# Attention with transposed exponentials and a row for the maximum, and expert weights split in eight pieces

## The edit

Scores are made as before to find the row maximum, now for two heads at a time in one two-bank tile (`score`, `row_max`). The negated maxima of four heads are written to a spare row position of each head, transposed (`turn_max`) and merged with q in the unused upper 16 rows of each head's strip of 32 (`with_max`). A second set of matmuls makes the scores again, transposed, keys on the partitions (`exponent`): the second of its two passes multiplies keys whose spare row is one (`k_one`, made by GpSimd in `ones`) with these queries, and so subtracts the maximum. Their exponentials go straight to `probT`, 128x1024 in one instruction, so the transposes of heads and their copies are gone. The matmuls of scores of one pair and of exponents of the pair three before alternate, each head in its own strip of 32 rows. Output of heads is evacuated by eight heads instead of four. GpSimd's split runs in eight pieces of 128x256 for each of its two instructions. ps_s and ps_e are single, of two banks each; before, ps_s, ps_pt and ps_p were double, of one bank.

```diff
+    LATE = 3
+    PIECES = 8
+    PIECE = KD * F // PIECES
...
-        ps_s = [psum(f"ps_s{i}") for i in range(2)]
-        ps_pt = [psum(f"ps_pt{i}") for i in range(2)]
-        ps_p = [psum(f"ps_p{i}") for i in range(2)]
-        ps_o, ps_f = psum("ps_o"), psum("ps_f")
+        ps_s, ps_e = psum("ps_s", 2), psum("ps_e", 2)
+        ps_p, ps_n, ps_o, ps_f = psum("ps_p"), psum("ps_n"), psum("ps_o"), psum("ps_f")
...
-                pool.tensor_copy(parts[i][:, 0], raw[i][:]).then_inc(hi_done[i], 1)
-                wait_apart(pool, started, hi_done[i], ONE + e + 1)
-                pool.tensor_tensor(parts[i][:, 1], raw[i][:], parts[i][:, 0].bitcast(F32), ALU.subtract)\
-                    .then_inc(split_done[i], 1)
+                for c in range(PIECES):
+                    piece = slice(PIECE * c, PIECE * c + PIECE)
+                    pool.tensor_copy(parts[i][:, 0, piece], raw[i][:, piece]).then_inc(hi_done[i], 1)
+                wait_apart(pool, started, hi_done[i], ONE + PIECES * (e + 1))
+                for c in range(PIECES):
+                    piece = slice(PIECE * c, PIECE * c + PIECE)
+                    ins = pool.tensor_tensor(parts[i][:, 1, piece], raw[i][:, piece], parts[i][:, 0, piece].bitcast(F32),
+                                             ALU.subtract)
+                ins.then_inc(split_done[i], 1)
+
+            def ones(b, p, i):
+                wait_apart(pool, started, k_split, ONE + BANKS * b + i + 1)
+                half = slice(HC // BANKS * i, HC // BANKS * (i + 1))
+                pool.tensor_scalar(k_one[p][:, half, :], k_lo[p][:, half, :].bitcast(F32), high_rows[:], max_row[:],
+                                   ALU.mult, ALU.add).then_inc(k_one_done, 1)
...
+            def exponent(p, s, i, n):
+                c, rows = place(s, i)
+                t, part = divmod(n, 2)
+                key, query = ((k_hi[p], q[p]), (k_one[p], q_max))[part]
+                return pe.matmul(ps_e[:, 512 * i + T * t:512 * i + T * t + T], key[rows, c, P * t:P * t + P],
+                                 query[rows, c, :], start=(part == 0), stop=(part == 1))
...
+            def pairs(b, p, s):
+                before = None if is_first(b) and s < LATE else (b, p, s - LATE) if s >= LATE else (b - 1, 1 - p, s - LATE + PAIRS)
+                wait_scores(b, s)
+                if before:
+                    wait_exponents(before[0], before[2])
+                for n in range(2 * ST):
+                    for i in range(2):
+                        last_s = score(p, s, i, n)
+                        if n == 2 * ST - 1 and i == 1:
+                            last_s.then_inc(s_done, 1)
+                        if before:
+                            last_e = exponent(before[1], before[2], i, n)
+                if before:
+                    last_e.then_inc(e_done, 1)
...
-            def turn_probs(b, h):
-
-                pe.wait_ge(exp_done, ONE + ST * (HEADS * b + h + 1))
-                pe.wait_ge(pt_evac[h % 2], ONE + HEADS // 2 * b + h // 2)
-                for j in range(ST):
-                    for i in range(ST):
-                        last = pe.transpose(ps_pt[h % 2][:, T * j + P * i:T * j + P * i + P],
-                                            prob[h % 2][:, i, P * j:P * j + P], ident)
-                last.then_inc(pt_done, 1)
+            def turn_max(b, u):
+                pe.wait_ge(max_done, ONE + PAIRS * b + 2 * u + 2)
+                pe.wait_ge(q_max_done, ONE + QUADS * b + u)
+                for i in range(ST):
+                    last = pe.transpose(ps_n[:, P * i:P * i + P], nmax[u % 2][:, i].rearrange("p h e -> p (h e)"), ident)
+                last.then_inc(nt_done, 1)
...
+            def row_max(b, s):
+                dve.wait_ge(s_done, ONE + PAIRS * b + s + 1)
+                m = 2 * (s % 2)
+                dve.tensor_reduce(nmax[s // 2 % 2][:, :, m:m + 2, DH].rearrange("p i h -> p h i"),
+                                  ps_s[:].rearrange("p (h i j) -> p h i j", h=2, i=ST), AX.X, ALU.max,
+                                  negate=True).then_inc(max_done, 1)
+
+            def with_max(b, p, u):
+                dve.wait_ge(nt_done, ONE + QUADS * b + u + 1)
+                dve.scalar_tensor_tensor(out=q_max[:, u, :], in0=q[p][:, u, :].bitcast(F32), scalar=high_rows[:],
+                                         in1=ps_n[:, 0:T], op0=ALU.mult, op1=ALU.add).then_inc(q_max_done, 1)
...
+            def exponentials(b, s):
+                act.wait_ge(e_done, ONE + PAIRS * b + s + 1)
+                if s % 2 == 0 and not (is_first(b) and s < 4):
+                    act.wait_ge(pv_done, ONE + QUADS * b + s // 2 - 1)
+                act.activation(probT[s % 4][:].rearrange("p h j i -> p (h j i)"), ps_e[:], ACT.Exp).then_inc(exp_done, 1)
```

More of the change, by code:

```diff
@@ L715, in attention @@
         xt_done, x_hi_done, x_split, v_done, v_evac = map(sem, ("xt_done", "ax_hi_done", "ax_split", "v_done", "v_evac"))
[L716 to L720, removed]
+        q_done, q_hi_done, q_split, k_done, k_hi_done, k_split, k_one_done = map(
+            sem, ("q_done", "q_hi_done", "q_split", "k_done", "k_hi_done", "k_split", "k_one_done"))
+        s_done, max_done, nt_done, q_max_done, e_done, exp_done, pv_done = map(
+            sem, ("s_done", "max_done", "nt_done", "q_max_done", "e_done", "exp_done", "pv_done"))
         ot_evac, to_done, rsum_done, norm_done = map(sem, ("ot_evac", "to_done", "rsum_done", "norm_done"))
@@ L733, in scale_of, with is_last, is_first @@
             return 1.0 / DH ** 0.5 if i == 0 else 1.0
[L735 to L738, removed]
         def over_sequences(eng, run):
[L742 to L746, removed]
+            run(0, 0)
+            with eng.Fori(0, SEQS // 2 - 2) as i:
+                run(2 * i + 1, 1)
+                run(2 * i + 2, 0)
+            for b in range(SEQS - 3, SEQS):
+                run(b, b % 2)
+        def is_last(b):
+            return isinstance(b, int) and b == SEQS - 1
+        def is_first(b):
+            return isinstance(b, int) and b == 0
         @block.sync
@@ L792, in split, with run @@
                 wait_apart(pool, started, split_stored[i], ONE + 16 * e)
-                pool.tensor_copy(parts[i][:, 0], raw[i][:]).then_inc(hi_done[i], 1)
-                wait_apart(pool, started, hi_done[i], ONE + e + 1)
-                pool.tensor_tensor(parts[i][:, 1], raw[i][:], parts[i][:, 0].bitcast(F32), ALU.subtract)\
-                    .then_inc(split_done[i], 1)
+                for c in range(PIECES):
[12 more added lines that the diff above has]
+                                   ALU.mult, ALU.add).then_inc(k_one_done, 1)
             root(0)
+            pool.wait_ge(mask_step, ONE + 8)
+            for i in range(BANKS):
+                ones(0, 0, i)
             root(1)
[L800 to L806, removed]
+            def run(b, p, e, i):
+                if not is_last(b):
+                    ones(b + 1, 1 - p, 0)
+                split(e, i)
+                if not is_last(b):
+                    ones(b + 1, 1 - p, 1)
+                if not (isinstance(b, int) and b >= SEQS - 2):
+                    root(b + 2)
+            run(0, 0, 0, 0)
+            with pool.Fori(0, SEQS // 2 - 2) as n:
+                run(2 * n + 1, 1, n, 1)
+                run(2 * n + 2, 0, n + 1, 0)
+            for b in range(SEQS - 3, SEQS):
+                run(b, b % 2, b // 2, b % 2)
         @block.tensor
@@ L814, in turn_x @@
                     for j in range(ST):
-                        last = pe.transpose(ps_p[0][:, T * k + P * j:T * k + P * j + P],
+                        last = pe.transpose(ps_p[:, T * k + P * j:T * k + P * j + P],
                                             xn[:, j, P * k:P * k + P], ident)
                 last.then_inc(xt_done, 1)
[L819 to L827, removed]
@@ L829, in project_q @@
-            def project_q(b, c):
-                if c == 0:
-                    pe.wait_ge(x_split, ONE + b + 1)
[L832 to L853, removed]
-                for i in range(ST):
[L855 to L858, removed]
@@ L860, in turn_probs, with project @@
-            def turn_probs(b, h):
-                pe.wait_ge(exp_done, ONE + ST * (HEADS * b + h + 1))
-                pe.wait_ge(pt_evac[h % 2], ONE + HEADS // 2 * b + h // 2)
-                for j in range(ST):
-                    for i in range(ST):
-                        last = pe.transpose(ps_pt[h % 2][:, T * j + P * i:T * j + P * i + P],
-                                            prob[h % 2][:, i, P * j:P * j + P], ident)
-                last.then_inc(pt_done, 1)
+            def project(i, half):
+                for m in range(HC // BANKS):
+                    c = HC // BANKS * half + m
+                    for k in range(KD):
+                        for n, (part, x) in enumerate([(0, x_hi), (0, x_lo), (1, x_hi)]):
+                            last = pe.matmul(ps_p[:, T * m:T * m + T],
```

(256 more changed lines are left out.)

196 lines of the change are left out of this document (56 added, 140 removed).

## What the kernel has to compute

```python
h = h + attn(layernorm(h), w_qkv, w_out)      # the stage that is changed
h = h + experts(layernorm(h), ...)            # 8 experts, two for each token

def attn(x, w_qkv, w_out):
    qkv = einsum('bte,fe->btf', x, w_qkv).reshape(b, t, 3, 16, 16)
    q, k, v = qkv[:, :, 0], qkv[:, :, 1], qkv[:, :, 2]
    scores = einsum('bihd,bjhd->bhij', q, k) * 16 ** -0.5
    weights = softmax(scores, axis=-1)
    attn = einsum('bhij,bjhd->bihd', weights, v)
    return einsum('btf,ef->bte', concat_heads(attn), w_out)
```

## Where the time went without the edit

| What | Before |
|---|---|
| Time, median of 3 runs (lowest to highest) | 2537.72 us (2536.84 to 2577.16) |
| Span of the profiled execution | 2533.5 us |
| Busy over the span: PE, PEld, DVE, ACT, POOL | 86%, 75%, 59%, 44%, 27% |
| Attention, first scores to last transposed head | 1106.1 to 1805.6 us |
| Of 1500 to 1600 us: PE, PEld, DVE, ACT, POOL busy | 89.54, 69.24, 66.00, 49.59, 14.07 us |
| Granted TensorE clock in 1500 to 1600 us, share of full | 0.86 |

### One profiled run, no edit

The page is one execution under the profiler, slowest core; times in us unless marked ns, Lnnn a source line. Parts: engine busy times, 40 slices in busy tenths (PEclk is TensorE's granted clock), DMA queues, the critical chain, the costliest instruction groups (busy, mean ns, idle before and its releaser), DMA issues. The chain is left out here.

```text
span 2533.5 us, 47705 instructions
## 1 busy us (share of the span) xinstructions
PE 2175.5 (86%) x14772; PEld 1892.2 (75%) x14773; DVE 1493.2 (59%) x3101; ACT 1123.8 (44%) x2335; POOL 677.7 (27%) x641
## 2 busy tenths in 40 slices
PE   2999999999999999859898998989757999999940
PEld 2888889989998888747676776767556999999940
DVE  3666656666656667546667666666556444444434
ACT  1445445545544444435454454545311555555520
POOL 4532521151115334321212111122001222222237
PEclk8999999999999999958788887878756999999975
DMA  4100000001000000021211212121060324112124
GB/s 118 46 13 0 17 19 0 0 18 38 0 0 1 1 0 0 1 84 51 97 53 62 87 50 99 50 94 72 24 242 30 110 100 172 38 41 103 39 68 146
DMA packets 46164, 138.15 MB, mean 55 GB/s; under 512 B 7952, under 2 KB 30736, under 8 KB 41872
## 3 DMA queue, kind: packets, MB, share of 16 engines
q1 hardware_dynamic: 34576, 105.75, 11.4%
q0 software_dynamic: 11520, 31.47, 4.2%
HBM read 85.82 MB, written 51.38 MB: 54 GB/s over the span
## 5 line engine op out<-in xcount | busy, mean ns | idle before, releaser
L491 ACT ACTIVATE hT<-ps_h,b_all 128x512 f32<-128x512 f32 x256 | 177.4, 693 | 481.5 <-PE ps_h L258 480.8
L1128 ACT ACTIVATE prob<-ps_s,nmax 128x256 f32<-128x256 f32 x512 | 214.7, 471 | 337.4 <-DVE nmax L984 336.9
L271 PE MATMUL ps_y<-w_hi,hT_hi 128*128 128x256 f32 x1024 | 293.4, 287 | 0.0
L271 PE MATMUL ps_y<-w_lo,hT_hi 128*128 128x256 f32 x1024 | 289.5, 283 | 0.0
L271 PE MATMUL ps_y<-w_hi,hT_lo 128*128 128x256 f32 x1024 | 288.8, 282 | 0.0
L984 DVE TENSOR_REDUCE nmax<-ps_s 128x2 f32<-128x512 f32 x256 | 174.9, 688 | 163.9 <-PE ps_s L856 163.9
L538 POOL TENSOR_TENSOR rstd<-var_eps,neg_half 128x4 f32<-128x4 f32 x72 | 98.7, 1371 | 602.0 <-DVE var_eps L333 595.3
L258 PE MATMUL ps_h<-x2T_hi,w_hi 128*128 128x512 f32 x512 | 211.5, 413 | 24.3 <-DVE x2T_lo L384 13.2
L1655 PE MATMUL e_ps_y<-ring,e_h_hi 128*128 x1152 | 221.2, 287 | 3.8 <-DVE e_y L1707 3.3
L390 DVE TENSOR_TENSOR hT_lo<-hT,hT_hi 128x512 fp32r<-128x512 f32 x256 | 180.6, 706 | 61.5 <-ACT hT_hi L491 61.4
L258 PE MATMUL ps_h<-x2T_lo,w_hi 128*128 128x512 f32 x512 | 203.1, 397 | 1.7 <-issue 1.7
(11 more groups left out here) (244 smaller groups left out, 5457.7 us busy)
## 6 DMA issues: line engine op xcount, KB each, us to landing
parts_dram<-expert_parts SPq DMA_DIRECT2D x16, 2048.0 KB, 7.4
ring<-parts_dram SPq DMA_DIRECT2D x16, 2048.0 KB, 13.0
expert_raw<-in_e_w SPq DMA_DIRECT2D x16, 1024.0 KB, 9.4
y_dram<-e_y POOLq DMA_DIRECT2D x72, 128.0 KB
w_raw<-in_w SPq DMA_DIRECT2D x8, 1024.0 KB, 5.7
xn_dram<-r_xn SPq DMA_DIRECT2D x8, 512.0 KB, 2.9
out<-result SPq DMA_DIRECT2D x32, 128.0 KB, 1.7
xg<-xn_dram,index POOLq DMA_INDIRECT x72, 2.8
```

Of the source, the lines that this page charges most:

```text
L271: last = pe.matmul(out, a[:, c % HB, tok], b[:, c, :], start=(c == 0 and i == 0 and j % 2 == 0), stop=(c == FC - 1 and i == 2), skip_group ...
L491: act.activation(dst[:, c % HB, :], ps_h[c % HB][:], ACT.Gelu, bias=b1_all[:, ds(l, 1), c])\
L1128: act.activation(prob[h % 2][:, i, :], ps_s[h % 2][:, T * i:T * i + T], ACT.Exp, bias=nmax[h % 2][:, i:i + 1]).then_inc(exp_done, 1)
```

## On the chip

Change in run time: -10.5%.

| | Before | After |
|---|---|---|
| Time, median (lowest to highest) | 2537.28 us (2532.38 to 2577.16) | 2269.95 us (2268.40 to 2275.29) |
| Ratio to before, 95% interval | | 0.8955 [0.8937, 0.8974] |
| Span of the profiled execution | 2533.5 us | 2272.6 us |
| Attention, from the first scores | 700 us (1106 to 1806) | 424 us (1117 to 1541) |
| Granted clock in that stage | 0.84 | 0.96 |

The highest time before, 2577.16 us, is an execution in a second, slower state of the chip, and the ratios here compare executions in the fast state alone.

What follows compares the result with a forecast made beforehand. TensorE was taken to bound the attention stage. The normalisation (70 to 75 us) and TensorE's work per head summed to 120 us (serial) to 235 us (overlapped) saved; 200 us was taken: 2338 us, range 2245 to 2425.

Steps and rivals of the forecast that it cites:

- The normalisation: First term, attention stage: with pieces an eighth as long VectorE gets in between two; 70 to 75 us back, about 4.5 a sequence.
- TensorE's work per head: Second term, attention: 16 matmuls a pair replace 2.50 us; with four new transpose groups, net 2.4 us a sequence serial, about 10 overlapped.
- a middle way: Attention stage: 200 us saved, taken between 120 us (matmuls of a pair serial) and 235 us (row strips overlapped).
- The figure chosen: Whole kernel: 200 us saved, to 2338 us, from a sum of 120 us serial to 235 us overlapped.
- The way to slower: Attention, scores in one buffer: every pair waits for its maximum, uncovered; 46 us a sequence, ending at 2575 us; slower 0.02.

## Review

### Why the prediction was nearly right in time, and where its sum was off

**What made the kernel faster.** Two things, of about the same size. The attention's normalisation no longer collides with GpSimd's split of weights: with the eight pieces put alone into the kernel before, it took 2403.2 us instead of 2537.3, 134 us: TensorE's waits and the lower clock behind them. And TensorE computes scores twice, in four strips of 32 rows at a time, in place of transposing the exponentials: this and what comes with it is the remaining 133 us, from 2403.2 to 2270.0 us. With the pieces alone TensorE was busy 552.8 of the stage's 558 us, so nearly all of this half had to come from its work.

**The normalisation was priced at its wait alone.** The prediction gave back 70 to 75 us of the 82.7 us that TensorE stood for the normalised rows. The waits that came back were 75 us (80.3 to 5.2 us in the attention stage, with the pieces alone), but that the size is right is partly luck: 20.5 of the 82.7 us are one wait at the start of the stage, which has nothing to do with the split and stays (20.6 us with the pieces alone, 21.1 us in the changed kernel). The waits for these rows gave 62 us; 13 us more came from waits for exponentials right behind them, which the prediction did not have. The step that failed is that nothing else was counted: behind each wait of 4.2 us the granted clock stayed at 0.50 until some 10 us after it. With the same matmuls TensorE's busy time fell from 619.7 to 552.8 us when the wait was gone, another 67 us. That it is the standing still which costs the clock was shown by filling the two waits of each sequence with useless matmuls: with the normalisation as slow as ever, the clock in the stage was 0.99 and the kernel took 2480.0 us. Filling most of the first wait only, with 2.2 us left in two parts, gave nothing (2546.6 us, clock 0.88).

**What freed the normalisation was named wrongly for the changed kernel.** The prediction said that VectorE is held up by GpSimd's subtraction and gets in between two pieces of it. It does get in when the pieces are alone, with steps of 402 to 492 ns, but between copies: there no step ran beside a subtraction of an eighth. In the changed kernel with the split in one piece the time is 2269.7 us, the same as with eight: GpSimd now makes the keys with the spare row first and waits for k there, up to 17 us. By the timeline this moves the split to the middle of the sequence, 5 us clear of the normalisation; no run took that wait out. The Trainium skill's page "SBUF — State Buffer", section "SBUF: two separate sides", says that a VectorE instruction in a two-port mode and a GpSimd instruction lock the pair of ports that they share: the first to start has it for the whole instruction, and the other is blocked that long. The durations before agree: a step that takes 0.4 us by itself took 1.9 us beside a copy of 1.89 us and 4.7 us beside a subtraction of 4.5 us, in 15 sequences; beside copies of an eighth it took no more than 0.49 us. In which mode VectorE ran, no trace here shows.

**TensorE's work per head was sized too carefully.** The prediction put a pair of heads at 1.9 to 2.0 us if its 16 matmuls follow one another and at 1.0 to 1.2 us if those of different strips overlap, and took a middle way. Four ran at a time: 0.68 us a pair, against 2.50 us for two heads before. TensorE's busy time fell by 188 us from the kernel with pieces alone to the changed one (552.8 to 364.9 us), 11.7 us a sequence where the prediction had about 10 us at best and 2.4 us at worst. With every head read from one strip of rows, as many matmuls took 2.10 us a pair and the kernel 2513.6 us: without the overlap the new attention would be 110 us slower than the old one with pieces, the lower clock of that run (0.79 in the stage) included. On the Trainium skill's page "TensorE: Matmul & The Clock Gate", section "Part 3: Packing small matmuls — row/col tiling", a speedup of 3.07 is given as measured for four row tiles; the pair here gives 2.10 / 0.68 = 3.1. The same section says that matmuls start and end strictly in program order. Here the records differ: with four matmuls of a strip queued in a row, those of four strips still started within 0.04 us, and the kernel took 2272.6 us, no longer than when they alternate in the queue.

**New waits were left out.** The prediction let all of TensorE's saved work count. In the changed kernel it waits 59 us in the stage, where with the pieces alone it waits 5 us: 30 us for the copy of the heads' output, 16 us for the low part of the next sequence's rows, 12 us for row maxima. Whether they come from TensorE's shorter work or from the single buffers and the larger groups of heads that the change also brought, no run separates. So in the stage the second half of the gain is 188 us of work less 54 us of new waits, 134 us.

**The sum.** 75 us of waits, 67 us of clock and 188 us of work, less 54 us of new waits, are 276 us, which is what the stage lost (700 to 424 us); the stretches around it are about 15 us longer in the profile, which leaves 261 us between the profiled executions, and 267 us between the medians. The figure chosen, 200 us saved, leaves about 128 us for TensorE's work beside some 72 us of waits (an estimate: the prediction did not split it). Two terms that it did not have, +67 and -54 us, nearly cancelled, which is luck; most of the 68 us by which 2338 us was off is the work, 188 us against about 128.

**The way to slower did not come.** Each pair was to wait for its maximum, 3.4 us eight times a sequence. The waits for maxima came to 12 us in all: projections or products with v mostly lie between one pair and the next and cover them.

### What to carry to other kernels

A wait of TensorE can have two prices: its length, and the slower stretch behind it. Compare the busy time of the same matmuls at the two granted clocks before you price a wait, and look for two small waits close together as well as for one long. Matmuls that use 32 rows were worth spreading over four strips here, even though something had to be computed twice, and what frees one engine from another may be the order of a queue rather than the size of its pieces.

### What the runs showed of the hardware that was not expected

- The order of matmuls in the queue did not matter for the overlap of strips: 2272.6 us with four of a strip in a row, 2270.0 us alternating.
- Two waits of 0.73 and 1.49 us with 0.7 us of work between them were followed by some 10 us at a granted clock of 0.50; 50 useless matmuls a sequence (about 6 us of TensorE, at 0.12 us each) made the kernel before 2.3% faster.
- The same wait did not always cost the same: in the changed kernel the wait of 1.6 us for the heads' output was followed by some 3 us at 0.50 in six of 15 sequences and by none in the other nine.
- With all matmuls of 32 rows in one strip the stage's clock was 0.79, with fewer waits than at 0.96 with four strips; behind every second wait of 1.6 us it stayed at 0.50 for some 24 us, in which TensorE was busy throughout. What keeps it low there was not tried.
